# Cross-attention scores as single full-precision products, the context norm folded into weights, and a new order of the steps

## What was changed

Queries and keys of the cross-attention are kept once, in float32, and each score is one float32 product. The context norm's weight goes into the key and value projection weights (scaled as they are split, the high part by ScalarE and the low part by VectorE) and its bias into a shift that is added when keys and values leave PSUM; the transposed context is split directly from PSUM, the high part by ScalarE, the low part by VectorE. The test for masked first keys sums one batch per partition on VectorE and counts by a one-column product. The mask work that needs the queries ("late") is a step of its own. The projections' input and the hidden layer have two buffers, the spread maxima and copied sums three instead of two. The steps are merged in a new order. The diff is cut to its core.

```diff
-           "W": [("split", i) for i in range(PIECES)], "N": [("keys", g) for g in GROUPS], "R": [("rows", i) for i in range(2)]}
-
-MIX = ("AANRAAACDWREDCWPNEDEPEIDCIPJDCCPIJDICDCJPIAPAIAJCJPHCJJHIDEPCEDEPDAPICJDCDAJIPAIEJAAPAKFABJFPBIFJIBKFAEBHFBNEBPBBEBBFAAE"
-       "CEFBNDFBFDFCBPCFBFBPYFYDPHFCFCDPFKBEBEBFCKDBCDBDBPBFEAIBJEBAAFPDFFFDIADFCDFDYIJCYCIJPCIJCJPAHIJIHJAEAPEEAJPIEJIJPAIPJBKB"
-       "FIFFJIFKBPEBHBFEBPBBBBFEBEFEPBBFBPFFBFBFBYBPBBBFBFFBFHFPFKBFFFFFYFYKY")
+           "W": [("split", i) for i in range(PIECES)] + [("shift",)], "N": [(n, g) for g in GROUPS for n in ("keys", "masks", "late")],
+           "R": [("rows", i) for i in range(2)], "L": [("flag",), ("general",)]}
+
+MIX = ("RRLAANLNCNEDECDNCPAJCWNCWDEPIWDJINDPIJCIPDCDPIAJPAAIAJHJCJIHDEPCDPCEPEDCIDCDPJEAJIPAJAHAPINAAFIFJBPIJBKBABEPCHBNEBABPFBF"
+       "EPBBFCEFNEFPEPDNBCKBBFBCBEBFFDBPFIFKYDYFDFCDBKDCDBCBBPJABANAFPCAPDPCDBJCEFCDFIPDCDBPAFAANFFFAFJAIFBFBYPIBYFJBIJPHHBJIPIJ"
+       "BPBFEBBEEPJPIHIJEIBJBFIFJIJBEFEFEKEFEFFFBFBBFKFBHBPBFKFBBFBFBBYFKBFFFFFFYYY")
...
-        xk_t = sb("xk_t", [128, 2, C, G, T])
+        xk_t = [sb(f"xk_t{i}", [128, 2, C, G, T]) for i in range(2)]
...
-        q2 = [sb(f"q2_{i}", [128, 2, C, G, 2, T], F32R) for i in range(2)]
+        q2 = [sb(f"q2_{i}", [128, C, G, 2, T]) for i in range(2)]
         ct = sb("ct", [128, 2, C, SP], F32R)
-        k2 = [sb(f"k2_{i}", [128, 2, G, C, SP], F32R) for i in range(2)]
+        k2 = [sb(f"k2_{i}", [128, G, C, SP]) for i in range(2)]
...
-        h = sb("h", [128, FF, G, T])
+        h = [sb(f"h{i}", [128, FF, G, T]) for i in range(2)]
...
-                if g:
-                    sp.wait_ge(*a_q0.done(g - 1))
-                    sp.wait_ge(*a_k0.done(g - 1))
-                    sp.wait_ge(*v_v0.done(g - 1))
-                sp.dma_start(xk_t[:, :, :, :, :].rearrange("p s c b t -> p (s c b t)"), xk_t_d[g]).then_inc(xk_loaded, 16)
+                if g > 1:
+                    sp.wait_ge(*a_q0.done(g - 2))
+                    sp.wait_ge(*a_k0.done(g - 2))
+                    sp.wait_ge(*v_v0.done(g - 2))
+                sp.dma_start(xk_t[g % 2][:, :, :, :, :].rearrange("p s c b t -> p (s c b t)"), xk_t_d[g]).then_inc(xk_loaded[g % 2], 16)
...
             load_queries(0)
+            load_x(1)
             sp.wait_ge(v0_loaded, 16)
             load_context(0)
-            sp.wait_ge(x_loaded[0], 16)
+            sp.wait_ge(xk_loaded[1], 16)
...
+            def flag():
+                pe.wait_ge(prep_dve, PREP_DVE)
+                pe.wait_ge(flag_steps, 2)
+                nc.tensor.matmul(gen_s[:, 0:1], first_masked[:, :], ones[0:B, :], start=True, stop=True, skip_group_check=True).then_inc(flag_counted, 1)
...
+            def shifts():
+
+                o = claim(pe, ("shift",))
+                pe.wait_ge(kv_loaded, 16)
+                pe.wait_ge(flat_loaded, 16)
+                for i in range(C):
+                    products([(unsplit[:, ci, 128 * i:128 * (i + 1)], vec[:, VEC["b2"] + ci:VEC["b2"] + ci + 1]) for ci in range(C)], o[:, 0, i:i + 1], start=i == 0)
+                end(products([(vec[:, VEC["b2"] + ci:VEC["b2"] + ci + 1].to_broadcast([128, CH]), unsplit[:, ci, U:2 * U]) for ci in range(C)], o[0:CH, 1, 0:U]))
...
-                for n, (qp, kp) in enumerate(TERMS):
-                    for r in range(R):
-                        rows = slice(32 * r, 32 * r + 32)
-                        m = nc.tensor.matmul(bank[r][0:T, 0:SP], q2[g % 2][rows, qp, c, b, e, :], k2[g % 2][rows, kp, b, c, :], start=n == 0, stop=n == 2, skip_group_check=True)
-                        if n == 2 and r % 2:
-                            end(m)
+                for r in range(R):
+                    rows = slice(32 * r, 32 * r + 32)
+                    m = nc.tensor.matmul(bank[r][0:T, 0:SP], q2[g % 2][rows, c, b, e, :], k2[g % 2][rows, b, c, :], start=True, stop=True)
+                    if r % 2:
+                        end(m)
...
-                    for n, (qp, kp) in enumerate(TERMS):
-                        for r in range(R):
-                            rows = slice(32 * r, 32 * r + 32)
-                            m = nc.tensor.matmul(bank[r][0:CH, 2 * c * T:2 * (c + 1) * T], k2[g % 2][rows, kp, b, c, ch * CH:(ch + 1) * CH],
-                                                 q2[g % 2][rows, qp, c, b, :, :].rearrange("p e t -> p (e t)"), start=False, stop=n == 2, skip_group_check=True)
-                            if c == C - 1 and n == 2 and r % 2:
-                                end(m)
+                    for r in range(R):
+                        rows = slice(32 * r, 32 * r + 32)
+                        m = nc.tensor.matmul(bank[r][0:CH, 2 * c * T:2 * (c + 1) * T], k2[g % 2][rows, b, c, ch * CH:(ch + 1) * CH],
+                                             q2[g % 2][rows, c, b, :, :].rearrange("p e t -> p (e t)"), start=False, stop=True, skip_group_check=True)
+                        if c == C - 1 and r % 2:
+                            end(m)
...
-            def context(g, b):
+            def context_hi(g, b):
                 if g or b:
-                    act.wait_ge(*p_ct_lo.at(g, b))
-                o = is_filled(act, ("cT", g, b))
-                for c in range(C):
-                    a_ct.step(nc.scalar.activation(ct_tmp[:, c, 0:S], o[:, c, 0:S], ACT.Identity, bias=col("b2")(c), scale=col("g2")(c)), g, 2 * b + c + 1)
+                    is_filled(act, ("v2", g, b - 1) if b else ("v2", g - 1, G - 1))
+                a_ct.step(nc.scalar.activation(ct[:, HI, :, 0:S], is_filled(act, ("cT", g, b))[:, :, 0:S], ACT.Copy), g, b + 1)
 
             def key2(g, b):
-                a_k2.step(nc.scalar.activation(k2[g % 2][:, HI, b, :, :], is_filled(act, ("k2", g, b))[:, :, 0:SP], ACT.Copy), g, b + 1)
+                if g == 0 and b == 0:
+                    act.wait_ge(*a_shift.done(0))
+                o = is_filled(act, ("k2", g, b))
+                for i in range(C):
+                    a_k2.step(nc.scalar.activation(k2[g % 2][:, b, i, :], o[:, i, 0:SP], ACT.Identity, bias=shift_k[:, i:i + 1]), g, C * b + i + 1)
+
+            def weights_hi(i):
+                if i == 0:
+                    act.wait_ge(kv_loaded, 16)
+                nc.scalar.activation(wkv2[:, HI, i, :], unsplit[:, i, :], ACT.Copy, scale=col("g2")(i)).then_inc(split_hi, 1)
...
+            def late_masks(g):
+                s, both = v_late, slice(slot(g, 0), slot(g, G))
                 dve.wait_ge(x_loaded[g % 2], g // 2 * 16 + 16)
-                s.step(nc.vector.reduce_sum(qsum[:, both], x_nat[:, both, :], AX.X), g, 4)
-                after(s, g)
-                s.step(nc.vector.tensor_scalar(qkeep[:, both], qsum[:, both], 0.0, None, ALU.not_equal), g, 5)
-                s.step(nc.vector.reciprocal(rvalid[:, both], valid[:, both]), g, 6)
-                after(s, g)
-                s.step(nc.vector.tensor_tensor(nanf[:, both], valid[:, both], rvalid[:, both], ALU.mult), g, 7)
-                s.step(nc.vector.tensor_tensor(no_keys[:, both], no_keys[:, both], qkeep[:, both], ALU.mult), g, 8)
+                s.step(nc.vector.reduce_sum(qsum[:, both], x_nat[:, both, :], AX.X), g, 1)
+                after(v_cnt, g)
+                s.step(nc.vector.reciprocal(rvalid[:, both], valid[:, both]), g, 2)
+                after(s, g)
+                s.step(nc.vector.tensor_scalar(qkeep[:, both], qsum[:, both], 0.0, None, ALU.not_equal), g, 3)
+                s.step(nc.vector.tensor_tensor(nanf[:, both], valid[:, both], rvalid[:, both], ALU.mult), g, 4)
+                after(s, g)
+                s.step(nc.vector.tensor_tensor(no_keys[:, both], no_keys[:, both], qkeep[:, both], ALU.mult), g, 5)
+                after(s, g)
+                if g < 2:
+                    dve.wait_ge(v_all_ready, 1)
+                    dve.wait_ge(prep_pool, 3)
+                for b in range(G):
+                    u = slot(g, b)
+                    v_kept[b].step(nc.vector.scalar_tensor_tensor(x_nat[:, u, :], v_all_g[:, G * g + b, :], no_keys[:, u:u + 1], x_nat[:, u, :], ALU.mult, ALU.add), g, 1)
...
-            def context_hi(g, b):
-                if g or b:
-                    is_filled(dve, ("v2", g, b - 1) if b else ("v2", g - 1, G - 1))
-                dve.wait_ge(*a_ct.at(g, 2 * b + 2))
-                v_ct_hi.step(nc.vector.tensor_copy(ct[:, HI, :, :], ct_tmp[:, :, :]), g, b + 1)
-
-            def key2_rest(g, b):
-                o = is_filled(dve, ("k2", g, b))
-                dve.wait_ge(*a_k2.at(g, b + 1))
-                v_k2.step(nc.vector.tensor_tensor(k2[g % 2][:, LO, b, :, :], o[:, :, 0:SP], k2[g % 2][:, HI, b, :, :].bitcast(F32), ALU.subtract), g, b + 1)
-
-            def query2_rest(g):
-                o = is_filled(dve, ("q2", g))[:, :, 0:G * T].rearrange("p c (b t) -> p c b t", b=G)
-                dve.wait_ge(*a_q2.done(g))
-                for e in range(2):
-                    hi, lo = (q2[g % 2][:, part, :, :, e, :] for part in (HI, LO))
```

(101 more changed lines are left out.)

77 lines of the change are left out of this document (39 added, 38 removed).

## What the kernel has to compute

```python
# layer 0: causal attention of x over ctx, relu projections, keys masked whose features sum to zero
Q = relu(x @ Wq.T + bq); K = relu(ctx @ Wk.T + bk); V = relu(ctx @ Wv.T + bv)
scores = einsum('bqd,bkd->bqk', Q_, K_) / sqrt(d)
scores = where(key_mask == 0.0, NEG, scores)
scores = where(tril == 0.0, NEG, scores)
x = layer_norm(softmax(scores) * query_mask @ V_ + x)
# layer 1: self-attention, cross-attention over ctx, feed-forward
q, k, v = split(layernorm1(x) @ sa_wqkv, 3)
result = x + attention(q, k, v, causal, padding) @ sa_wproj + sa_bproj
xq = layernorm(result, ln2_g, ln2_b)
xs = layernorm(ctx, ln2_g, ln2_b)
k2, v2 = split(xs @ ed_wkv, 2); q2 = xq @ ed_wq
result += softmax(q2 @ k2.T * scale) @ v2 @ ed_wproj + ed_bproj
result += relu(layernorm3(x) @ ff_w1 + ff_b1) @ ff_w2 + ff_b2
```

## Where the time went without the edit

| what | value |
|---|---|
| median of three runs | 398.82 us (398.64 to 401.52) |
| profiled execution | 397.9 us, span 396.1 us |
| TensorE matmul busy | 336.6 us (85%), 4450 instructions |
| VectorE busy | 242.8 us (61%) |
| ScalarE busy | 171.4 us (43%) |
| GpSimd busy | 69.6 us (18%) |
| chain that ended last | PE 63%, DVE 19%, ACT 8%, issue 4%, DMA 4% |
| mean granted TensorE clock | 0.978 of full speed |

### One profiled run, no edit

The page is one execution under the profiler, slowest core; times in us unless marked ns, Lnnn a source line. Parts: engine busy times, 40 slices in busy tenths (PEclk is TensorE's granted clock), DMA queues, the critical chain, the costliest instruction groups (busy, mean ns, idle before and its releaser), DMA issues.

```text
span 396.1 us, 10338 instructions
## 1 busy us (share of the span) xinstructions
PE 336.6 (85%) x4450; PEld 269.4 (68%) x4450; DVE 242.8 (61%) x574; ACT 171.4 (43%) x293; POOL 69.6 (18%) x77
## 2 busy tenths in 40 slices
PE   2787888998898988889989998998896999777995
PEld 2565666976686776667677775787674688565874
DVE  4786798765658665767856644297757741635311
ACT  1337445356532165532457344636071167333340
POOL 2023453131420011012102002532050110100000
PEclk9989969999999999999999999999989999989999
DMA  6783001100000004000000000010000000000001
GB/s 192 188 335 119 6 21 64 40 2 2 2 23 2 2 7 141 6 1 25 2 2 3 2 3 2 25 62 17 2 2 2 0 2 3 2 2 2 2 3 46
DMA packets 4249, 13.48 MB, mean 34 GB/s; under 512 B 518, under 2 KB 1654, under 8 KB 3947
## 3 DMA queue, kind: packets, MB, share of 16 engines
q1 hardware_dynamic: 3928, 12.72, 9.7%
q10 hardware_dynamic: 276, 0.10, 0.1%
HBM read 11.89 MB, written 0.92 MB: 32 GB/s over the span
## 4 chain that ended last, share of the span: by engine, by line
PE 63%; DVE 19%; ACT 8%; issue 4%; DMA 4%; POOL 1%; SPq 0%; DVEq 0%; ACTq 0%
PE ring L495 33%; PE ring L729 6%; ACT exps L838 6%; DVE negmax L993 6%; DVE negmax L967 5%; PE ring L616 4%; PE ring L744 4%; PE ring L596 4%; PE ring L590 3%; PE ring L628 3%; PE acc L641 2%; DMA xk_t<-in_xk_t 2%; DMA w_qk<-in_w_qk 2%; PE ring L608 1%; DVE v L1130 1%
## 5 line engine op out<-in xcount | busy, mean ns | idle before, releaser
L993 DVE TENSOR_REDUCE negmax<-ring 112x2 f32<-112x750 f32 x64 | 57.1, 935 | 16.3 <-PE ring L729 15.2
L838 ACT ACTIVATE exps<-ring 125x896 f32<-125x896 f32 x48 | 41.4, 915 | 26.7 <-PE ring L744 26.7
L1214 POOL TENSOR_SCALAR_AFFINE_SELECT exps<-exps 112x896 f32<-112x896 f32 x32 | 31.4, 1005 | 100.4 <-ACT exps L838 100.4
L967 DVE TENSOR_REDUCE negmax<-ring 112x8 f32<-112x896 f32 x32 | 33.4, 1086 | 18.5 <-PE ring L596 18.5
L838 ACT ACTIVATE exps<-ring,pad 112x896 f32<-112x896 f32 x32 | 30.5, 1005 | 25.3 <-PE ring L628 25.3
L641 PE MATMUL acc<-exps,v 125*17 125x112 f32 (+1 forms) x1280 | 39.6, 264 | 1.1 <-POOL exps L1214 0.5
L729 PE MATMUL ring<-k,q 32*112 32x376 f32 x384 | 24.8, 357 | 14.1 <-DVE negmax L993 8.6
L641 PEld LDWEIGHTS acc<-exps,v 125*17 125x17 f32 (+1 forms) x1280 | 28.6, 98 | 8.8 <-issue 4.7
L729 PEld LDWEIGHTS ring<-k,q 32*112 32x112 f32 x384 | 15.1, 169 | 21.8 <-issue 19.4
L495 PE MATMUL ring<-w_b,h 128*112 128x256 f32 x128 | 29.4, 383 | 0.0
L616 PE MATMUL ring<-maxrows,sel 32*125 32x224 f32 (+1 forms) x320 | 19.5, 316 | 9.1 <-ACT exps L838 2.6
(11 more groups left out here) (139 smaller groups left out, 591.8 us busy)
## 6 DMA issues: line engine op xcount, KB each, us to landing
c_nat<-in_ctx SPq DMA_DIRECT2D x4, 750.0 KB
w_b<-in_w_b SPq DMA_DIRECT2D x1, 2304.0 KB, 9.7
xk_t<-in_xk_t SPq DMA_DIRECT2D x4, 448.0 KB, 4.3
w_a<-in_w_a SPq DMA_DIRECT2D x1, 1280.0 KB, 6.0
xh<-in_keys SPq DMA_DIRECT2D x4, 224.0 KB, 4.7
x_nat<-in_x SPq DMA_DIRECT2D x4, 224.0 KB, 2.6
out<-x SPq DMA_DIRECT2D x4, 224.0 KB, 2.4
w_qk<-in_w_qk SPq DMA_DIRECT2D x1, 512.0 KB, 6.3
```

The costliest lines, as they stand in the source:

```text
L838: return nc.scalar.activation(exps[0:k, EXP_AT[job], :, :], o[0:k, :, 0:4 * T], ACT.Exp, bias=bias)
L967: v_max[b].step(nc.vector.tensor_reduce(negmax[0][:, slot(g, b), 2 * m_:2 * m_ + 2, :], o[0:T, :, 0:4 * T].rearrange("p r (j t) -> p r j t ...
L993: x_max[b].step(nc.vector.tensor_reduce(negmax[1][:, b, 2 * m_:2 * m_ + 2, i], o[0:T, :, 0:S], AX.X, ALU.max, negate=True), g, 2 * i + m_ + 1)
L1214: p_masked[b].step(nc.gpsimd.affine_select(e, e, [[0, 8], [1, T]], ALU.is_ge, 0.0, base=0, channel_multiplier=-1), g, k)
```

## On the chip

Faster: a run takes 3.4% less time than it did.

The kernel takes 385.17 us (383.21 to 387.12) against 398.73 us, a ratio of 0.9659 (95% interval 0.9572 to 0.9746). The profiled execution took 384.1 us, its span is 382.3 us and its mean granted clock 0.995 (0.978 before).

The account below looks back on a forecast made before the run. The prediction took TensorE to bound the kernel, busy 336.6 of 396.1 us. It summed 398.8 + 1 (products) - 6 (hand-overs) - 5 (start) to about 389 us, range 377 to 403.

Parts of the forecast that it names:

- The products: Cross scores on TensorE: one full-precision product replacing three rounded ones, between 3 us less and 8 more, taken as 1 more.
- the forecast's yardstick: TensorE's sums of values: 16 full-precision products of 112 columns, 0.96 us per 448 columns, or some 0.75 without the drain.
- The hand-overs: Context to cross scores: three fewer hand-overs, and score steps waiting for VectorE come free sooner; 6 us less.
- the 8 to 10 forecast: VectorE ends some 8 to 10 us lighter: key and query low parts go, the context's low part comes to it.
- The start: Second group begins sooner through two input buffers, cheaper keyless test and late mask work; 5 of 13 us idle time back.
- the way to a slower end: Full-precision products cost 0.96 us per 448 columns, adding 8 us, and the new order only moves waits: about 406 us.

## Looking back

### Why the prediction was right, and where its reasons were not

The forecast of 389 us, and of a gain of 2.5%, held: 385.2 us were measured, 3.4% less. Its sum, 1 us more for the products, 6 less for shorter hand-overs and a lighter VectorE, 5 less at the start, came out near the time, but none of the three terms was what it said, and the largest cause was not a term of it. That the sum came so near is in part luck: errors in both directions met in it.

**The main cause is that the new order of the steps, with the rest of the change, and the removal of VectorE's low-part steps work only together.** With the single products alone, in the old order, the kernel took 404.9 us (ratio 1.0124). With the new order and all else of the change, but the work of three products and of the low parts put back (computed, but not used), it took 401.8 us (1.0049). With both it takes 385.2 us (0.9659), where two effects that merely added would give about 1.017 (1.0124 + 1.0049 - 1). The whole change in the old order is no better: 416.7 us. TensorE was idle 57.9 us and 57.0 us in the two halves, 59.5 us before, and 40.5 us in the whole. The change gains 19.0 us of idle time and pays 5.2 us of longer work; the difference, 13.8 us, is that of the two spans.

**The products: wrong in size.** Their cost was put at 1 us, in a range from 3 less to 8 more, by taking about 0.2 us of a float32 step for the drain of its last products. The score steps grew by 4.0 us in all and the shifted ones by 2.0, so 6.0 us. A score step holds TensorE 0.83 us instead of 0.70, which by the number of products makes one float32 product cost about 3.6 rounded ones (3 x 0.83 / 0.70). By columns and without the drain taken off, the forecast's yardstick gave 0.81 us for such a step, so the term was mis-sized by the drain, which no run shows.

**The hand-overs: the step that failed.** The forecast gave 6 us to the shorter chain and the lighter VectorE as if they paid by themselves. In the old order they do not: with 12.8 us less to do on VectorE TensorE waited 8.7 us for the cross maxima, as before (8.6). The old order has other work at the places where TensorE would wait for low parts: in the trace before it waited for them 0.8 us in all, so their removal had little to free. The new order has less there, and with the low-part steps put back into it these waits make 6.7 us and others grow: where the context's keys are followed by the spread of self-attention's maxima, TensorE waits 0.34 us, and 2.28 us when VectorE has first to make the keys' low part. Of the three hand-overs the forecast counted, that of the context's low part was not tried by itself. VectorE's work fell by 16.2 us, more than the 8 to 10 forecast; among other things the copy of the context's high part (4.4 us) had gone to ScalarE.

**The start: right in size, wrong in cause.** It was to give 5 us, by the second buffer of the projections' input, the cheaper keyless test and the late mask work. By 40 us TensorE had been busy for 6.7 us more than before (33.5 us against 26.8). The bias-row products and the first projections took 3.5 us longer there, and the kernel before lost 1.7 us to a clock of 0.52 and 0.62 from 24 to 28 us; that leaves about 5 us of headway, an estimate. But the buffer did not make it. Added to the single products in the old order, the buffer and its early load gave 1.6 us, within the uncertainty of the two runs; the wait before for this input had been only 1.0 us of idle time. With the first 75 steps in the new order and the others in the old, the kernel took 405.9 us, with all in the old order 416.7, with all in the new 385.2. So the start of the order is worth 10.7 us to the changed kernel and the rest 20.7; with the new start alone the changed kernel is still 7.2 us slower than the kernel before. Part of the 10.7 may come from where the new steps were placed by hand in the old order. Moving the bias-row products back behind the first projections cost 2.6 us, with intervals that overlap.

**The order: what the forecast left out.** It was allowed for only as what lets the buffers be used, and, in the way to a slower end, as something that merely moves the waits. It is worth 31.5 us on the changed kernel (416.7 - 385.2), some of it perhaps owed to the placing by hand. How much of that the buffers for the input, the hidden layer and the spread maxima carry was not tried by itself, but the order cannot stand without some of them: it starts the second group's first projections before the first group has made its values, so both groups' inputs must be held at once.

**The clock: also left out.** The mean granted clock rose from 0.978 to 0.995. With TensorE at work throughout, that is worth at most 396.1 x 0.022 - 382.3 x 0.005 = 6.8 us. Many falls to the lower clock come right behind waits of TensorE: before, one of 2.27 us from 348 us is followed by a clock of 0.50 from 352 to 354 us; with the low parts put back, one of 2.28 us from 233 us by 0.50 from 236 to 242 us. Not every wait does this: in that same run two waits of 2.28 and 2.29 us, which end at 59 and 83 us, are followed by a clock of 1.00. So the higher clock may be a part of what the short waits buy; the two were not separated. The Trainium skill, "TensorE: Matmul & The Clock Gate", section "HAM oscillation — how this bites in real kernels", describes a kernel in which the products start slow after each wait of some 3 to 5 us for a transfer. Here the waits were on VectorE and shorter, and the traces agree in part: of the ten waits over 2 us that all the runs have after TensorE's first product, eight were followed by a fall, two were not.

What stays open is the share of the folded context norm, the cheaper keyless test and the late mask work. They are in all the runs of the changed kernel and were not taken out one by one. Nor was an order made anew for three products with the rest of the change: the 401.8 us are those of the order that came with the single products, and a kernel with low parts might do better in an order of its own.

### What to carry to other kernels

A saving on an engine that is not the bottleneck is worth what the order of the queues lets through. When steps are removed from a statically ordered kernel, order it anew before judging them; either half alone may look like a loss. Ask first how long the bottleneck engine waits for the work that is to go: here it was 0.8 us. Price a change of number type by start-to-start times of whole steps in the trace, not by the durations of single records, and look at the mean granted clock along with the waits: in these runs eight of ten waits of over 2 us were followed by a stretch at half clock.

### What the runs showed of the hardware

In the eight traces TensorE waited ten times for more than 2 us after its first product. Eight of these waits, of 2.27 to 2.67 us, were followed within 2 us by a granted clock of 0.50, the lower of its two levels (1.2 GHz instead of 2.4). In the run with three products, where it was 0.50 from 236 to 242 us, a step of 0.96 us took 1.70. The two others, in the same run, were not:
```profile
83.02 0.71 PE L614 MATMUL ring<-ident_r,spread 112*128 112x112 f32 x4 [2.29 <-DVE spread L1011]
82.00:84.00 2.00, 0.98 (x8) 0.99 (x9) 1.12 (x6) 0.54 (x2) 0.00 (x0) 1.00 0.00 0
84.00:86.00 2.00, 2.00 (x21) 1.86 (x23) 0.04 (x1) 0.13 (x1) 0.00 (x0) 1.00 0.04 8
```
So the length of a wait did not by itself decide whether the clock fell.

The kernel after has such a fall too, after several shorter waits, the longest 1.14 us. Its windows (clock third from the end):
```profile
42.00:46.00 4.00, 2.48 (x34) 1.94 (x34) 3.62 (x11) 1.50 (x3) 0.42 (x1) 1.00 0.09 10
46.00:48.00 2.00, 1.21 (x20) 1.24 (x24) 1.90 (x5) 1.59 (x2) 1.36 (x3) 0.75 0.27 94
48.00:50.00 2.00, 2.00 (x40) 1.33 (x36) 1.90 (x4) 1.13 (x2) 1.10 (x2) 0.50 0.00 0
```
Twelve rounded products of 376 columns, four at a time, took 0.70 us from start to start, and four float32 ones 0.83. Three rounded products were thus cheaper on TensorE than one in float32; what they cost was VectorE's work on the low parts, and the memory for them.
